# Holding the loads of block 2 and all later ones until x of block 1 has landed (graph layer, layer norm, 8 cores)

**Profile.** One profiled execution on the slowest core, in us unless ns is written; L12 is line 12 of the kernel. 1 busy time (PEld: TensorE's weight loads), 2 busy tenths in 40 slices (PEclk: granted clock), 3 DMA queues, 4 the chain that ended last, 5 costly groups with the idle time before them and its releaser, 6 DMA issues.

```text
span 109.2 us, 1599 instructions; the slowest of 8 cores (108.1 to 109.2 us)
## 1 busy us (share of the span) xinstructions
PE 101.2 (93%) x556; PEld 87.7 (80%) x556; DVE 78.5 (72%) x108; ACT 47.2 (43%) x44; POOL 5.3 (5%) x8
## 2 busy tenths in 40 slices
PE   6994999999999999999999999999999999999900
PEld 4773888888888889989988998899998888888900
DVE  0326938617999999996799911999978039867880
ACT  5222257177539528704950007999120024413160
POOL 0000000000000000000000000000019600000000
PEclk9999999999999999999999999999999999999997
DMA  2969999999999999999999920000000000000225
GB/s 47 199 219 323 308 329 321 339 324 327 315 339 324 330 303 336 315 327 315 315 283 350 396 72 0 0 0 0 0 6 0 0 0 0 0 0 0 99 96 192
DMA packets 5383, 20.34 MB, mean 186 GB/s; under 512 B 512, under 2 KB 640, under 8 KB 3840
## 3 DMA queue, kind: packets, MB, share of 16 engines
q1 hardware_dynamic: 5376, 20.25, 58.3%
HBM read 19.20 MB, written 1.05 MB: 185 GB/s over the span
## 4 chain that ended last, share of the span: by engine, by line
PE 86%; DMA 6%; DVE 2%; issue 1%; SPq 1%; DVEq 0%
PE agg L509 18%; PE agg L510 18%; PE agg L511 18%; DMA raw<-operands 6%; PE acc L511 4%; PE acc L510 4%; PE acc L509 4%; PE acc L581 3%; PE acc L586 3%; PE acc L580 3%; PE agg L540 3%; PE agg L546 3%; PE agg L543 3%; SPq L253 1%; DVE sums L500 0%
## 5 line engine op out<-in xcount | busy, mean ns | idle before, releaser
L347 DVE TENSOR_TENSOR lo<-raw,hi 128x512 fp32r<-128x512 f32 (+3 forms) x24 | 34.7, 1464 | 12.5 <-ACT hi L300 7.8
L509 PE MATMUL agg<-hi 128*128 128x512 f32 (+1 forms) x102 | 36.5, 358 | 0.0
L510 PE MATMUL agg<-lo,hi 128*128 128x512 f32 (+1 forms) x102 | 36.5, 358 | 0.0
L511 PE MATMUL agg<-hi,lo 128*128 128x512 f32 (+1 forms) x102 | 36.5, 358 | 0.0
L300 ACT ACTIVATE hi<-raw 128x2048 fp32r<-128x2048 f32 (+1 forms) x11 | 17.6, 1604 | 16.3 <-DMA raw<-operands 9.1
L511 PEld LDWEIGHTS agg<-hi,lo 128*128 128x128 f32 x102 | 19.3, 189 | 2.8
L509 PEld LDWEIGHTS agg<-hi 128*128 128x128 f32 x102 | 19.3, 189 | 2.7
L510 PEld LDWEIGHTS agg<-lo,hi 128*128 128x128 f32 x102 | 19.3, 189 | 2.7
L298 ACT ACTIVATE hi<-raw 128x1536 fp32r<-128x1536 f32 x5 | 7.4, 1486 | 12.1 <-PE agg L511 11.1
L347 DVE TENSOR_TENSOR lo<-sums,hi 128x2048 fp32r<-128x2048 f32 x5 | 11.4, 2286 | 0.0
L511 PE MATMUL acc<-hi,lo 128*128 128x256 f32 x40 | 11.3, 283 | 0.0
(11 more groups left out here) (60 smaller groups left out, 102.5 us busy)
## 6 DMA issues: line engine op xcount, KB each, us to landing
raw<-operands SPq DMA_DIRECT2D x12, 1024.0 KB, 14.9
raw<-operands SPq DMA_DIRECT2D x8, 256.0 KB, 6.8
raw<-operands SPq DMA_DIRECT2D x4, 512.0 KB, 10.7
w_raw<-weight SPq DMA_DIRECT2D x1, 1024.0 KB, 15.7
residual<-x_rows SPq DMA_DIRECT2D x1, 1024.0 KB, 18.1
out<-sums SPq DMA_DIRECT2D x4, 256.0 KB, 2.2
bias_all<-bias SPq DMA_DIRECT2D x1, 256.0 KB, 16.2
eye_raw<-identity SPq DMA_DIRECT2D x1, 64.0 KB, 17.8
```

Of the source, the lines that this page charges most:

```text
L347: return nc.vector.tensor_tensor(destination, source, high.bitcast(FP32), ALU.subtract)
L509: nc.tensor.matmul(target, left_hi, right_hi, start=start, stop=False)
L510: nc.tensor.matmul(target, left_hi, right_lo, start=False, stop=False)
L511: return nc.tensor.matmul(target, left_lo, right_hi, start=False, stop=stop)
```

**Starting point.**

| what | value |
|---|---|
| time, median of 3 runs | 111.74 us (110.35 to 112.53) |
| the profiled execution's own time | 110.78 us |
| its span, slowest of 8 cores | 109.2 us (cores 108.1 to 109.2) |
| TensorE matmuls busy | 101.2 us (93%) |
| VectorE busy | 78.5 us (72%) |
| ScalarE busy | 47.2 us (43%) |
| DMA queue of the loads and stores | 5376 packets, 20.25 MB, 58.3% of 16 engines' span |
| chain that ended last | PE 86%, DMA 6%, DVE 2% |

**Computes.**

```python
def reference(x, adj, L0_gnn_weight, L0_gnn_bias):   # x 4096x512, adj 4096x4096, weight 512x512, all float32
    support = jnp.matmul(x, weight)
    output = jnp.matmul(adj, support) + bias
    return _layernorm(x + output, axis=-1)           # eps 1e-5, no scale or shift
```

**Change tried.** Ahead of the issue of the first load of block 2, SyncE now waits until the load of x of block 1 has landed. Since SyncE issues in order, every later load (blocks 2 and 3, the single blocks, the double blocks, the weight and so on) is also issued only after that. The four transfers of blocks 0 and 1 are issued as before. Nothing else changes.

```diff
                     if KINDS[before] == "W":
                         sp.wait_ge(crossed_ready, SEVENTHS.index(before) + 1)
+                if i == 2:
+
+                    sp.wait_ge(opening_x_landed[1], DMA)
                 if i < OPENING:
                     sp.dma_start(raw_x(i), opening_blocks[:, i, X]).then_inc(opening_x_landed[i], DMA)
                     sp.dma_start(raw_adj(i), opening_blocks[:, i, ADJ]).then_inc(landed[i], DMA)
```

**Estimate beforehand.** TensorE was taken to set the end, with only its opening waits for data open to gain. Terms -0.95 - 0.1 + 0.2, about -0.8 us, gave 110.9 us, range 109.5 to 112.4.

**After the run.** Slower: a run takes 2.0% more time than it did.

| | before | with the change |
|---|---|---|
| time, median of 5 runs each, first chip | 111.22 us (110.35 to 112.53) | 113.32 us (112.64 to 115.05) |
| ratio, 95% interval | | 1.0204 (1.0156 to 1.0253) |
| on a second chip | 110.64 us, median of 19 | 112.45 us, median of 4 |
| ratio there, 95% interval | | 1.0123 (1.0042 to 1.0205) |

The change makes the kernel slower, by 1.2% on one chip and 2.0% on the other (0.4 to 2.5% by the intervals). The medians are of all runs, while the ratios leave out runs in a slow state (two of five and one of four with the change), and so the lines here are of the execution on the second chip (112.39 us) and not of the slow one profiled on the first (114.5 us).

What follows compares the result with a forecast made beforehand.

Steps and rivals of the forecast that it cites:

- the gain: Ahead of block 1: with later loads held back, adj lands near 7.9 us and TensorE's 0.95 us gap goes.
- the sum: Opening: -0.95 us ahead of block 1, -0.1 us, +0.2 us lost at the first single block; about -0.8 us.
- the restart: Loads behind block 1: engines dry one to two microseconds, then over 300 GB/s; 0.2 us lost at the first single block.
- The slack: First single block: low part ready about 16.9 us, multiplied at 18.3 us; 1.4 us of slack, less the 0.95 us won.
- The path that the prediction named for the other side: Restart takes 3 us or more; blocks 2, 3, first single 2 to 3 us late: 113.5 us; slower by over 2%: 0.09.

**Why the prediction was wrong.**

The main cause, outright: the hold (SyncE waits for x of block 1 before it issues block 2) lets the DMA engines run nearly dry between 6 and 8 us, the loads come back too slowly, and block 3 and the first single block reach TensorE too late. (Blocks 0 to 3 each come as two transfers of 256 KB, x and adj; the first single block, the fifth, is one of 512 KB.) Everything behind the start of the first single block takes the same 91 us in the five profiles compared, so that start sets the end. On the core that sets the time it went from 18.28 us to 19.83 us, and the span from 109.2 us to 110.9 us; as means of the eight cores from 17.85 to 18.67 us and from 108.86 to 109.78 us. With the same wait, but block 2 queued ahead of it, the time was that of the kernel before (ratio 1.0012, 0.9974 to 1.005); the first single block was then also issued 1.0 us earlier than with the change, which no run separates from the bytes left in the queue.

Right: the gain. The prediction said that held-back loads let adj of block 1 land near 7.9 us, so that the 0.95 us gap of TensorE ahead of block 1 goes. adj of block 1 was cast at 7.64 us instead of 9.42 us, and block 1 started at 8.21 us without a gap; block 0 also started 0.71 us sooner (5.17 us for 5.88 us), of which the sum had 0.1 us. Block 1 thus began 1.78 us earlier between the slowest cores of the two profiles, which are different cores of different chips. As means of the eight cores block 0 began 0.19 us and block 1 0.97 us earlier, close to the 1.05 us forecast.

Wrong: the restart. The prediction said that the engines run dry for one to two microseconds, that loads then come at over 300 GB/s, and that 0.2 us would be lost at the first single block; it found time enough for block 2, rightly (no gap there on the core that sets the time), and put nothing on block 3. These lines are the stretches of 2 us of the kernel before, core 5 (stretch; length; busy time and count of TensorE's matmuls and weight loads, VectorE, ScalarE and GpSimd; granted clock; busy share of the DMA engines; GB/s):

```profile
6.00:8.00 2.00, 2.00 (x9) 1.65 (x10) 0.94 (x2) 0.40 (x1) 0.00 (x0) 1.00 0.94 144
8.00:10.00 2.00, 1.05 (x6) 0.57 (x4) 0.58 (x2) 0.23 (x1) 0.00 (x0) 1.00 1.08 319
10.00:12.00 2.00, 2.00 (x9) 1.65 (x10) 1.35 (x3) 0.63 (x1) 0.00 (x0) 1.00 1.04 341
12.00:14.00 2.00, 2.00 (x11) 1.64 (x10) 2.00 (x5) 0.64 (x1) 0.00 (x0) 1.00 0.97 330
```

and these of the changed kernel, core 1, in the execution on the second chip:

```profile
6.00:8.00 2.00, 2.00 (x10) 1.50 (x8) 0.63 (x3) 0.63 (x1) 0.00 (x0) 1.00 0.31 108
8.00:10.00 2.00, 2.00 (x10) 1.52 (x9) 1.27 (x3) 0.28 (x1) 0.00 (x0) 1.00 0.87 279
10.00:12.00 2.00, 2.00 (x10) 1.52 (x9) 1.55 (x3) 0.35 (x1) 0.00 (x0) 1.00 0.92 147
12.00:14.00 2.00, 2.00 (x9) 1.31 (x7) 0.08 (x1) 0.63 (x1) 0.00 (x0) 1.00 1.00 299
```

The last two columns are the reading. The engines' share falls to 0.31 in the dry stretch, and there is a second dip, 147 GB/s between 10 and 12 us, with the engines at a share of 0.92. As means of the eight cores the four stretches had 218, 308, 332 and 314 GB/s before, and 124, 256, 180 and 295 GB/s with the change. Over 2 us each that is 0.63 MB less (317 GB/s in sum, times 2 us), worth 2.0 us at the 320 GB/s of later stretches. A third of it lies in the dry stretch (0.19 MB, 6 to 8 us); the rest is the slow restart behind it, for which the sum had no more than its 0.2 us. With the hold one block later the same four stretches had 276, 281, 287 and 280 GB/s, without a second dip; against that kernel 0.30 of 0.54 MB lie in the dry stretch, so the split depends on what one compares with. What makes the engines slow in the restart was not tested. By an estimate from the means of all such stretches from the start on, the 2.62 MB of the first five blocks had come in by 12.5 us before, 14.2 us with the change, 12.5 us with the hold one block later, 15.1 us with the hold until adj of block 1 and 12.1 us with the hold until x of block 0, and in all five the first single block is rounded 1.6 to 1.9 us after that: it is the bytes that are late.

The slack. Before, the first single block was rounded at 14.09 us and with the change at 16.14 us, as means of the eight cores: 2.05 us later, where the prediction had allowed 1.4 us of slack less the 0.95 us won. On the core that sets the time it is 2.89 us (14.41 to 17.30 us).

The sum redone on the cores that set the time, from block starts. Block 0 starts 0.71 us sooner, and the stretch from block 0 to block 1 shrinks from 4.11 to 3.04 us, to block 2 from 2.85 to 2.83 us; from block 2 to block 3 it grows from 2.72 to 4.11 us and on to the first single block from 2.72 to 4.68 us. That is -0.71 - 1.07 - 0.02 + 1.39 + 1.96 = +1.55 us, where the prediction had -0.95 - 0.1 + 0.2. As means of the eight cores it is -0.19 - 0.78 + 0.00 + 0.83 + 0.96 = +0.82 us. The step that failed is the last term of the sum: the restart, put at 0.2 us, cost 1.39 us at block 3 and 1.96 us at the first single block (0.83 and 0.96 us as means).

The path that the prediction named for the other side (a restart of 3 us or more makes blocks 2, 3 and the first single block late; 113.5 us) is the one that happened. Its condition was met only roughly: from the issue of block 2 to the first use of it took 2.5 to 3.45 us on the eight cores, 2.74 us on the core that sets the time. The Trainium skill, DMA: Bandwidth & Descriptors, section "Anatomy of one DMA", gives a transfer about 2.0 us of fixed cost beside its bytes, for transfers issued from GpSimd; for 256 KB that would be an estimated 2.6 us, and the trace has 2.74 us for a transfer issued by SyncE into a nearly empty queue. The same page of the Trainium skill, section "Rules for kernel authors", advises issuing transfers early, so that this cost overlaps with work. The runs agree in part: the hold that drained the queue lost 1.2 to 2%, and a shorter hold, until x of block 0, won 0.6% (ratio 0.9938, 0.9899 to 0.9977).

The choice of core. The slack was read on one core, but the time is that of the slowest of eight, and in the profile with the change the first product of the first single block started between 18.07 and 19.83 us. A mean of 18.67 us would have cost 0.8 us; the slowest core cost 1.55 us. That is measured across two chips. On the second chip alone, over the runs that the ratio counts, the mean core lost 1.26 us (108.44 to 109.70 us) and the slowest 1.5 us (109.3 to 110.8 us), so there most of the loss is on every core and the choice of core is the small part. On the first chip it is the larger: the mean core lost 0.70 us (108.86 us in the one profile before, 109.56 us in the three runs that count) and the slowest 2.2 us (109.2 to 111.4 us). With the hold made 0.88 us longer still (until adj of block 1) the mean core grew by 0.68 us in the profiles, yet the time did not (112.41 us against 112.45 us); why isn't settled.

**What to carry to other kernels.**

Holding later loads back does speed up the first ones: adj of block 1 was cast at 7.57 us with the change, at 8.49 us with block 2 beside it and at 9.00 us with no hold (means of the eight cores). But hold only so long that the engines still have work when the next load is issued. Here about 0.5 MB left to load when the hold ended was enough to lose nothing and about 0.1 MB was not (both estimated from the rates of the 2 us stretches), and releasing at the first landing (x of block 0) was the best of the places tried. Price a dry queue as the dry stretch, the slow stretch behind it and the issues that stand ahead of the load that TensorE wants, and compare with the slack of the slowest core.

**What the runs showed that was not expected.**

The stretch behind the first product of the first single block took 90.9 to 91.3 us on all 40 cores of the five profiles compared (before, the change, the three other holds), whatever the opening did: the later issue of the whole stream, from 2.9 us to about 7 us, has no price beyond the opening.

In each of these profiles the start of the loads shows a dip: about 250 GB/s between 2 and 4 us and 133 to 165 GB/s between 4 and 6 us, as means of the cores, at a DMA share of 0.9 or more. The second dip of the changed kernel has the same shape, some 6 us later. Its cause is open.

In the execution profiled on the first chip, core 7 stood 2.43 us ahead of the first single block, and behind that gap its granted clock was 0.59 and 0.55 in two stretches of 2 us, 1.2 GHz for most of them (matmuls of 0.63 us instead of 0.39 us), back at 1.00 after that:

```profile
18.00:20.00 2.00, 0.00 (x0) 0.00 (x0) 1.08 (x1) 1.81 (x2) 0.00 (x0) 1.00 0.92 313
20.00:22.00 2.00, 1.71 (x4) 1.41 (x5) 1.96 (x3) 1.62 (x3) 0.00 (x0) 0.59 1.03 363
22.00:24.00 2.00, 2.00 (x6) 1.53 (x5) 1.85 (x2) 0.55 (x1) 0.00 (x0) 0.55 0.91 340
24.00:26.00 2.00, 2.00 (x10) 1.63 (x9) 0.00 (x0) 1.78 (x1) 0.00 (x0) 1.00 1.02 356
```

From the first product of that block to the end this core took 92.7 us instead of 91 us, and its span was 112.9 us.
